# Silu of the shared expert's gate on ScalarE, its product with the up half on GpSimd

**Profile.** How to read it: one execution, slowest core, us unless ns; L and a number is a source line. 1 busy time by engine, 2 the same in 40 slices (tenths; PEclk the granted TensorE clock), 3 DMA queues, 4 the chain that set the end, 5 groups by cost and what they waited for, 6 DMA issues and landing times.

```text
span 1030.9 us, 16676 instructions
## 1 busy us (share of the span) xinstructions
PE 896.9 (87%) x4352; PEld 653.6 (63%) x4353; DVE 823.2 (80%) x1348; ACT 530.8 (51%) x1000; POOL 744.6 (72%) x465
## 2 busy tenths in 40 slices
PE   6787556679999899989999999889999999998993
PEld 2333244556666566656666565659988999897993
DVE  5787899999999899989999616766989979898000
ACT  3767734456665666656665322135544555454551
POOL 1536699889999899989993101148877798787873
PEclk9788666789999999999999989989999999999998
DMA  6467832482228522562210410254767667684433
GB/s 205 152 248 287 341 104 87 158 294 77 70 63 307 181 81 82 208 239 80 82 61 31 155 52 11 91 174 113 225 162 215 179 186 221 156 243 94 79 61 41
DMA packets 70259, 151.94 MB, mean 147 GB/s; under 512 B 7601, under 2 KB 24881, under 8 KB 64578
## 3 DMA queue, kind: packets, MB, share of 16 engines
q1 hardware_dynamic: 59682, 126.78, 35.5%
q0 software_dynamic: 10528, 24.65, 11.9%
HBM read 112.61 MB, written 38.80 MB: 147 GB/s over the span
## 4 chain that ended last, share of the span: by engine, by line
PE 47%; DVE 24%; issue 16%; POOL 5%; DMA 4%; ACT 2%; DVEq 1%; SPq 0%; POOLq 0%; ACTq 0%
PE bank L694 7%; PE bank L798 6%; PE bank L800 6%; PE bank L799 6%; DVE bank L1430 6%; PE bank L713 6%; DVE gs L1444 4%; PE bank L640 4%; PE bank L569 3%; DVE e_gu_lo L1595 2%; DMA m_u<-u_scratch 2%; DVE e_gu_hi L1594 2%; PE bank L787 1%; DVE h_p L1430 1%; PE bank L596 1%
## 5 line engine op out<-in xcount | busy, mean ns | idle before, releaser
L1236 POOL TENSOR_TENSOR dbu<-bcs,m_w 128x2048 f32<-128x2048 f32 x64 | 295.6, 4620 | 20.1 <-DMA u_scratch<-p_u 8.5
L974 ACT ACTIVATE bank<-m_dt,c_a 128x512 f32<-128x512 f32 x256 | 171.7, 686 | 166.4 <-DVE gs L1444 166.2
L1430 DVE TENSOR_TENSOR_SCAN bank<-bank,dbu 128x512 f32<-128x512 f32 x192 | 229.7, 1215 | 11.3 <-issue 6.5
L694 PE MATMUL bank<-ws_gu,f_xnT 128*128 128x352 f32 x576 | 191.3, 473 | 2.0 <-ACT f_hT L996 2.0
L640 PE MATMUL bank<-ident,gs 128*128 128x128 f32 x768 | 132.5, 304 | 52.0 <-DVE gs L1444 44.1
L640 PEld LDWEIGHTS bank<-ident,gs 128*128 128x128 f32 x768 | 96.4, 154 | 105.8 <-DVE gs L1444 82.9
L694 PEld LDWEIGHTS bank<-ws_gu,f_xnT 128*128 128x128 f32 x576 | 106.6, 197 | 49.0 <-issue 5.0
L798 PE MATMUL bank<-e_gu_hi,e_xT_hi 128*128 x376 | 130.0, 346 | 7.1 <-POOL e_xT_lo L1298 5.0
L1444 DVE TENSOR_TENSOR gs<-bank,bcs 128x512 f32<-128x512 f32 x192 | 126.9, 667 | 0.0
L800 PE MATMUL bank<-e_gu_hi,e_xT_lo 128*128 x376 | 121.8, 324 | 0.0
L799 PE MATMUL bank<-e_gu_lo,e_xT_hi 128*128 x376 | 121.8, 324 | 0.0
(11 more groups left out here) (176 smaller groups left out, 1688.2 us busy)
## 6 DMA issues: line engine op xcount, KB each, us to landing
bcs<-bc_scratch SPq DMA_DIRECT2D x32, 1024.0 KB, 9.0
e_gu<-in_wgu SPq DMA_DIRECT2D x16, 1408.0 KB
e_dn<-in_wdn SPq DMA_DIRECT2D x16, 512.0 KB
out_rows<-xt SPq DMA_DIRECT2D x18, 256.0 KB, 2.1
p_x<-in_x SPq DMA_DIRECT2D x4, 1024.0 KB, 6.8
u_scratch<-p_u SPq DMA_DIRECT2D x4, 1024.0 KB, 4.4
silu_z_scratch<-p_sz SPq DMA_DIRECT2D x4, 1024.0 KB, 5.6
dt_scratch<-p_dt SPq DMA_DIRECT2D x4, 1024.0 KB, 4.4
```

The costliest lines, as they stand in the source:

```text
L694: last = mm(dst[:, 0:I], lhs[t], ws_gu[:, t, off:off + I], start=t == 0, stop=t == KH - 1)
L974: f(HS[k % RING_H][:], m_dt[:, q % 2, :], ACT.Exp, scale=c_a[:, q, n:n + 1]).then_inc(exp_done, 1)
L1236: g.tensor_tensor(part_, Bs[:, gr * GRP:(gr + 1) * GRP, :], w, ALU.mult).then_inc(dbu_ready, 1)
L1430: v.tensor_tensor_scan(to, h, dbu[:, n, :], 0.0, ALU.mult, ALU.add).then_inc(scan_done, 1)
```

**Starting point.**

| what | value |
|---|---|
| time of the profiled execution, span | 1030.9 us |
| median of the timed runs | 1036.01 us |
| window 250 to 300 us, busy of 50 | VectorE 49.65, GpSimd 49.34, TensorE 47.22, ScalarE 33.18 |
| window 300 to 350 us (new batch loaded), busy of 50 | VectorE 46.63, GpSimd 43.43, TensorE 45.35, ScalarE 28.85 |
| VectorE, product with C at the same place of two steps | 381.71 and 408.99 us: one step is 27.28 us |
| GpSimd in one step | 4 groups of 4.62, 4 products of 1.27, 1.26, 0.55, 2 products of the silu of 0.93 |
| ScalarE, silu of a 128x352 bank (experts, line 1137) | 465 ns |
| ScalarE, the three operations of a silu half (lines 987, 988, 990) | 444, 452, 498 ns |

**Task.**

```python
# x: (4, 512, 512); ctx: (4, 512, 256)
# 1. state-space layer: conv, x_proj, dt; then for 4 batches, 512 channels, 16 states, 512 steps
state = state * exp(dt * A) + (dt * u) * B_t
y     = sum_n(state * C_t);  y = (y + D * u) * silu(layernorm(x))
x     = x + y
# 2. mixture of experts over t = layernorm(x), 2048 rows, H = 512, SI = 704
gu = t @ shared_gate_up                       # 512 -> 2 * 704
y  = (silu(gu[:, :SI]) * gu[:, SI:]) @ shared_down
y += sum over the 2 chosen of 16 experts of the same form (inner size 352), weighted
x  = x + y
```

**Change tried.** ScalarE's Silu replaces tanh, half copy and the raising by one. Both halves are done together after decay 7 of a step, no longer one after decay 6 and one after decay 8. ScalarE then copies the up rows out of PSUM after decays 10 and 13. GpSimd multiplies silu and up copy after its groups 1 and 2, where it had multiplied the two parts of the silu after group 0. VectorE's product (after scans 9 and 13, and in the tail) is gone.

```diff
-SWISH_AFTER = 0
+PRODUCT_AFTER = (1, 2)
+UP_AT = (10, 13)
-JOIN_AT, GATE_AT, HT_AT, XN_AT, XNT_AT = 7, (6, 8), 2, (14, 10), (15, 15)
+JOIN_AT, GATE_AT, HT_AT, XN_AT, XNT_AT = 7, 7, 2, (14, 10), (15, 15)
...
             def gate(fx, c):
                 act.wait_ge(gate_ready, 2 * fx[0] + c + 1)
                 act.wait_ge(h_ready, 1 + 2 * fx[0])
-                f(f_sg[:, c, :], GU[c][:, 0:I], ACT.Tanh, scale=0.5)
-                f(f_g[:, c, :], GU[c][:, 0:I], ACT.Copy, scale=0.5).then_inc(sg_ready, 1)
-                act.wait_ge(sg_ready, 2 * fx[0] + c + 1)
-                f(f_sg[:, c, :], f_sg[:, c, :], ACT.Identity, bias=1.0).then_inc(raised, 1)
+                f(f_sg[:, c, :], GU[c][:, 0:I], ACT.Silu).then_inc(sg_ready, 1)
+
+            def u_copy(fx, c):
+                act.wait_ge(up_ready, 2 * fx[0] + c + 1)
+                f(f_g[:, c, :], GU[c][:, 0:I], ACT.Copy).then_inc(u_taken, 1)
...
-                    if n in GATE_AT:
-                        c = GATE_AT.index(n)
-                        if rows:
-                            gate((j[0] + 1, (q + 1) % TB), c)
-                        elif q == DT - 1:
-                            gate((0, 0), c)
+                    if n == GATE_AT and (rows or q == DT - 1):
+                        for c in range(2):
+                            gate((j[0] + 1, (q + 1) % TB) if rows else (0, 0), c)
+                    if n in UP_AT and (rows or q == DT - 1):
+                        u_copy((j[0] + 1, (q + 1) % TB) if rows else (0, 0), UP_AT.index(n))
...
-                    if rows and gr == SWISH_AFTER:
-                        swish(((b - 1) * DT + q, q))
+                    if rows and gr in PRODUCT_AFTER:
+                        product(((b - 1) * DT + q, q), PRODUCT_AFTER.index(gr))
...
-            def swish(f):
-
-                for c in range(2):
-                    pool.wait_ge(raised, 2 * f[0] + c + 1)
-                    g.tensor_tensor(f_sg[:, c, :], f_sg[:, c, :], f_g[:, c, :], ALU.mult).then_inc(swish_ready, 1)
+            def product(f, c):
+
+                pool.wait_ge(u_taken, 2 * f[0] + c + 1)
+                pool.wait_ge(hT_ready, 1 + 2 * f[0])
+                g.tensor_tensor(f_h[:, c, :], f_sg[:, c, :], f_g[:, c, :], ALU.mult).then_inc(h_ready, 1)
...
-            def hidden(f, c):
-                dve.wait_ge(swish_ready, 2 * f[0] + c + 1)
-                dve.wait_ge(up_ready, 2 * f[0] + c + 1)
-                dve.wait_ge(hT_ready, 1 + 2 * f[0])
-                v.tensor_tensor(f_h[:, c, :], f_sg[:, c, :], GU[c][:, 0:I], ALU.mult).then_inc(h_ready, 1)
```

More of the change, by code:

```diff
@@ L52 @@
 MOMENTS_AT, VARIANCE_AT, OFFSET_AT = (11, 12), (10, 0), (13, 3)
-JOIN_AT, GATE_AT, HT_AT, XN_AT, XNT_AT = 7, (6, 8), 2, (14, 10), (15, 15)
-TAKE_AT, LOGITS_AT, GATED_AT, HIDDEN_AT, STATS_AT, ADD_AT = 2, 5, 4, (9, 13), (8, 1), 15
+UP_AT = (10, 13)
+JOIN_AT, GATE_AT, HT_AT, XN_AT, XNT_AT = 7, 7, 2, (14, 10), (15, 15)
+TAKE_AT, LOGITS_AT, GATED_AT, STATS_AT, ADD_AT = 2, 5, 4, (8, 1), 15
 def last_in_bank(k):
@@ L260, in program @@
             xt0_loaded xt1_loaded xt2_loaded xt3_loaded var_ready rstd_ready norm_ready xn_ready xn0_stored xn1_stored xnT_ready xnT_copied lg_ready lg_copied
-            gate_ready up_ready sg_ready raised swish_ready h_ready hT_ready hT_copied down_ready down_added out_stored
+            gate_ready up_ready sg_ready u_taken h_ready hT_ready hT_copied down_ready down_added out_stored
             trash_stored rt_max rt_exp rt_mask rt_rank rt_oh rt_table tables_ready
@@ L281, in program @@
          xt0_loaded, xt1_loaded, xt2_loaded, xt3_loaded, var_ready, rstd_ready, norm_ready, xn_ready, xn0_stored, xn1_stored, xnT_ready, xnT_copied, lg_ready,
-         lg_copied, gate_ready, up_ready, sg_ready, raised, swish_ready, h_ready, hT_ready, hT_copied, down_ready, down_added,
+         lg_copied, gate_ready, up_ready, sg_ready, u_taken, h_ready, hT_ready, hT_copied, down_ready, down_added,
          out_stored, trash_stored, rt_max, rt_exp, rt_mask, rt_rank, rt_oh, rt_table,
-         tables_ready) = [s[n] for n in names[at:at + 44]]
+         tables_ready) = [s[n] for n in names[at:at + 43]]
         xt_loaded = [xt0_loaded, xt1_loaded, xt2_loaded, xt3_loaded]
@@ L1084, in whole @@
                 gate(fx, 1)
+                u_copy(fx, 0)
+                u_copy(fx, 1)
                 hT_copy(fx, 0)
@@ L1100, in _ @@
             xn_of(0)
+            u_copy((first + 1, 1), 0)
+            u_copy((first + 1, 1), 1)
             hT_copy((first + 1, 1), 0)
@@ L1121, in _ @@
             gate((NT + 1, 1), 1)
+            u_copy((NT + 1, 1), 0)
+            u_copy((NT + 1, 1), 1)
             def x_copy(k, par):
@@ L1183, in _ @@
             g = nc.gpsimd
+            from_one(pool, h_ready)
             g.memset(ident[:], 0.0).then_inc(pool_step, 1)
@@ L1271, in _ @@
             for n in POOL_N:
-                if n == POOL_N[SWISH_AFTER + 1]:
-                    swish((first, 0))
+                if n in (POOL_N[2], POOL_N[3]):
+                    product((first, 0), (POOL_N[2], POOL_N[3]).index(n))
                 times_c(B - 1, DT - 1, n)
@@ L1276, in _ @@
                 rstd((first + q, q))
-            swish((first + 1, 1))
+            for c in range(2):
+                product((first + 1, 1), c)
             rstd((NT - 1, TB - 1))
             for f in range(first + 2, NT + 2):
-                swish((f, f % TB))
+                for c in range(2):
+                    product((f, f % TB), c)
             pool.wait_ge(tables_ready, 1)
@@ L1342, in _ @@
             v = nc.vector
-            for count in (h_ready, down_added, ey_taken):
+            for count in (down_added, ey_taken):
                 from_one(dve, count)
@@ L1532, in slot @@
                         gated(*((b, i - 1, q - 1) if q else (b - 1, i - 1, DT - 1)))
[L1533 to L1538, removed]
                     if rows and q == 0:
@@ L1563, in whole @@
             def whole(f):
-                for c in range(2):
-                    hidden(f, c)
                 add_shared(f)
@@ L1615, in _ @@
                 row_offset((first + q, q))
-            for c in range(2):
-                hidden((first + 1, 1), c)
             split(0, 0, None, (0,))
@@ L1686, in _ @@
             link(v.reduce_sum(r_p[:], r_mp[:], AX.X))
-            hidden((NT, 0), 0)
             link(v.tensor_copy(r_pi[:], r_p[:]))
@@ L1698, in _ @@
             link(v.tensor_tensor(r_tok[:], r_tok[:], r_r[:], ALU.subtract))
-            hidden((NT, 0), 1)
             cs = K * NT
@@ L1715, in _ @@
             split(0, 0, None, (2,))
-            for c in range(2):
-                hidden((NT + 1, 1), c)
             split(1, 1, None, (0, 1))
```

**Outcome.** The kernel now needs 3.6% more time.

The changed kernel took 1073.92 us as a median (four runs, 1068.97 to 1079.25), against 1037.09 us for the kernel before in the same comparison; the ratio is 1.0365, 95% interval 1.0324 to 1.0406. The forecast was slower, 1049 us, with a range up to 1058 us: the side was right and the size was a third of what came (12 of 37 us).

The account below looks back on a forecast made before the run. VectorE and GpSimd, both busy over 49 of 50 us, were taken to bound the scan steps. Twelve steps add 14 us, batch changes may return 2, the tail adds about 1: 1049 us, 8 in 10 between 1041 and 1058.

Parts of the forecast that it names:

- ScalarE has time to spare, but two loads a step stand in its queue.: Twelve scan steps: ScalarE, busy 33 of 50 us, gets table loads of 1.28 us before the silu and before the next decay.
- VectorE would stand about 2.0 us longer before scan 8.: Scan steps: loads and silus after decay 7 take 3.5 us, decay 8 ends near 411.6, VectorE waits about 2.0 us longer.
- Net of VectorE's two products, 0.86 us a step, that would be 1.15 us a step.: Scan steps: VectorE's longer wait less two dropped products of about 0.43 us each gives 1.15 us a step, 14 over twelve.
- Silu releases the up matmuls some 3 us later, which TensorE may partly absorb.: Scan steps: TensorE's up matmuls are released some 3 us later, perhaps partly absorbed; no separate cost was given.
- The up copies on ScalarE.: Scan steps, after decays 10 and 13: counted as ScalarE work of 0.46 us each, with no wait for TensorE.
- GpSimd keeps its work when it takes the product over.: Scan steps: GpSimd swaps two products for two of the same shape, 932 ns each, and keeps its 27.2 us a step.
- The batch changes may take back 2 us.: At the batch changes, where VectorE already idles about 3 us, 2 us of the loss may be regained.
- The tail costs about 1 us.: Tail: two more loads for the router's exp and a GpSimd product 0.4 us longer, against a freer VectorE; about 1 us.

**Why the prediction had the side and missed the size.**

The main cause of the 37 us is Silu's table, and it costs in two ways: directly, as a stall of VectorE behind the loads, and through TensorE, whose up matmuls are released late and then mostly run at half the granted clock. With tanh in Silu's place, all else as in the change, the kernel took 1045.8 us, 0.91% over the kernel before instead of 3.65%; its scan part ended 3.7 us late instead of 34.9. With tanh and the same two loads in each step, but behind the release of the up matmuls, it took 1055.0 us and the scan part ended 18.2 us late. So of 34.9 us some 14.5 (18.2 - 3.7) are the loads where they delay no release, 16.7 (34.9 - 18.2) come through TensorE, and 3.7 are left for the rest of the change. These are single traces; the medians of the timed runs (0.91%, 2.30% and 3.65% over the kernel before) give the two halves as 1.4% each, so neither is shown to be the larger.

- *ScalarE has time to spare, but two loads a step stand in its queue.* Right. Each took 1.28 us and none was there with tanh. The Trainium skill, "ScalarE activation tables: per-element evaluation and per-set limits", section "What a function is on this engine", puts two functions of different sets one load of 1283 ns apart and asks for no switch within a set; this trace agrees, with a mean of 1283 ns in every group of loads of the kernel.
- *VectorE would stand about 2.0 us longer before scan 8.* Right: 2.06 us in each plain step, up to 2.29 right behind a change of batch.
- *Net of VectorE's two products, 0.86 us a step, that would be 1.15 us a step.* This step failed. The measured step grew by 3.57 us, from 27.28 to 30.85. VectorE did save its 0.86 us, but its new waits are 2.06 + 0.87 + 1.20 = 4.13 us, and 4.13 - 0.86 = 3.27 of the 3.57. The new waits before scans 11 and 14 (0.87 and 1.20 us) are the part that the sum lacked. Nor was there anything to win: without loads and without waiting copies the kernel stood at 1.0024 of the time before (0.9991 to 1.0057), so a lighter VectorE did not shorten the step, of which GpSimd was busy for 27.0 us of 27.56.
- *Silu releases the up matmuls some 3 us later, which TensorE may partly absorb.* This is the term that was taken as nothing, and it was about half of the loss. TensorE was busy for 26.0 of the 27.27 us of a step, a row that the prediction had at hand as 47.22 of 50. It idled 2.85 us for the silu, then ran for about 4 us mostly at half clock (granted 0.62 as a mean of 4.5 us): up, sum and two down matmuls that take 2.6 us from start to start at full clock took 4.3 us. ScalarE met that lateness at its up copies, 1.21 and 2.76 us, and held back the decays queued behind them. The idle time alone would have been taken up: in the one plain step of the change where TensorE idled the same 2.85 us and kept its full clock the step took 29.22 us, no more than with the loads behind the release (29.33), and not 30.85. Silu put alone into the kernel before shows the same, 29.4 us at full clock and 30.3 to 30.6 otherwise. So what the prediction left out is the fall of the clock, 1.6 us a step. Why it fell behind most of these stretches and not behind all is not shown. That a late release is enough by itself is shown by the kernel without any table load in the steps that only released the up matmuls late: TensorE idled 3.25 us, its clock fell to 0.52, and the kernel took 1082.6 us, more than the change.
- *The up copies on ScalarE.* They were counted as work (0.46 us each) and not as waits. They are where the lateness reaches ScalarE, and not its cause: with copies that don't wait the kernel still took 1064.8 us, and in the step that was read closely ScalarE then stood 4.32 us at the copy of the finished row. And Silu put alone into the kernel before, with no copy on ScalarE, took 1066.5 us and ended its scan part 34.0 us late, though part of this is VectorE's two products, which that kernel keeps.
- *GpSimd keeps its work when it takes the product over.* Right as far as the runs can tell: with tanh and copies that don't wait the kernel was level with the one before, so no cost of the move above some 6 us shows.
- *The batch changes may take back 2 us.* Two steps around a change of batch took 59.1 us before (313.91 to 373.02) and 64.5 after (323.15 to 387.69), 5.4 us more and so less than the 7.1 us of two plain steps; the idea held, for a small sum.
- *The tail costs about 1 us.* Not settled. The two more loads came (three in the tail against one). From the end of the scan part to the routing table it is 94.3 us before and 98.7 after, but the three kernels that have tanh and waiting copies in the same tail needed 93.7, 97.5 and 98.7 us.

The two halves of the load's cost seem to overlap, since 2.06 us of VectorE's stall give TensorE that much to catch up. The late release alone cost 41.1 us of scan part over tanh (44.8 - 3.7), more than loads and late release together, 31.2 us (34.9 - 3.7). But it also came 0.4 us later and had the lower clock in every plain step, and no run takes these apart from the overlap.

**What to carry to other kernels.**

Price a delay on an engine with time to spare at every engine that waits for it, and begin with the one with the least slack: through TensorE's late start and lower clock the loads cost about as much again as they did directly. Read the granted clock behind every new idle stretch of TensorE, and compare steps that differ in it alone. If a function of another table must stand in a busy loop, let whatever releases TensorE go ahead of the load, and keep each operation that waits for TensorE out of the place in the queue where the bottleneck's inputs stand behind it. An experiment that takes away one such wait may only move it, so read which wait comes next before calling it the cause.

**What the runs showed of the hardware.**

- TensorE's granted clock can fall after a short idle stretch within a dense stream, and need not. Idle for 2.85 us it came back at 0.62 as a mean of 4.5 us in the step shown, and at 1.00 behind the same 2.85 us in another plain step of the same trace. Idle for 3.25 us it came back at 0.52 over 3.2 us. Idle for 1.46 us, in the kernel with the loads behind the release, it stayed at 1.00 in every step. Between steps with the same loads and the same idle time the fall cost 1.6 us (30.85 against 29.22), and 2.9 us with copies that don't wait (31.94 against 29.01).
- A table load starts right behind the operation before it. Decay 7 runs from 394.26 to 394.95 us, the load starts at 394.97, the silu at 396.26: the whole switch takes 1.31 us, of which the load is 1.28. The Trainium skill, "ScalarE: Activation LUTs", "What ACT_TABLE_LOAD costs", adds some 1380 ns of drain to each switch. No row here shows that drain, and the measurement decides.
